# One program for attention and FFN: three FFN chunks ahead of the last output projection, TensorE transposes in a slotted prologue, first K/V statistics one period later

## The edit

- The two program blocks become one; there is no barrier between them. Tiles of stage B's first work (`wr`, `lnT`, `xnT`, `hact`, `gb` and statistics) move out of stage B; the large ones lie in the same memory as `xT`, which is free once the last query projection is done. PSUM is shared by name in both stages.
- In attention steps 56 to 61, GpSimd loads the first six weight blocks, and steps 57 to 61 load, measure and normalize the first four tiles of stage B; DMA transposes them after that. TensorE computes three gate/up chunks before the last output projection, ScalarE and VectorE finish them.
- Stage B's SyncE and GpSimd streams begin with a wait for the last residual updates and their stores (`stored`).
- The prologue becomes 19 slots of two tiles. Each tile is transposed by eight TensorE transposes into PSUM; ScalarE copies the even ones and VectorE the odd ones into `xT`. K, V and query copies move to ScalarE; the query weights are loaded in eight parts, one per slot.
- The statistics of the first four K/V tiles move from the end of period 5 into the gate/up chunks of period 6, and the last tiles of `B` to later chunks.

```diff
+        big = T("big", [128, 8 * S], BF16)
+        wr = [big[:, i * 2048:(i + 1) * 2048] for i in range(NWR)]
+        lnT, xnT, hact = big[:, 12288:16384], big[:, 16384:20480], big[:, 20480:32768]
...
+        def gate_up_chunk(E, k, m):
+            wl.wait(E, m)
+            for o in (0, 1024):
+                for c in range(8):
+                    i = E.matmul(ps[k % 2][:, o // 2:o // 2 + 512], wr[m % NWR][:, o + c * 128:o + c * 128 + 128],
+                                 lnT[:, c * 512:(c + 1) * 512], start=(c == 0), stop=(c == 7))
+            i.then_inc(gu_ok, 1)
...
-                        E.dma_start_transpose(out=xt_out(t), in_=xn[t % 3][:, :]).then_inc(
-                            tl.count(t, t % 3), 16)
...
 # VectorE, prologue
+                    for u in range(SLOTS):
+                        if 1 <= u <= 16:
+                            negmean(u - 1)
+                        if u < 16:
+                            stats(2 * u)
+                            stats(2 * u + 1)
+                        if 1 <= u <= 16:
+                            E.wait_ge(tr_ok, 2 * u)
+                            E.tensor_copy(xt_out(2 * u - 1), psT[1]).then_inc(xTd_ok, 1)
+                        for h in QHEADS.get(u - 1, ()):
+                            qnorm(h, psS)
+                        if u >= 4 and u % 2 == 0:
+                            knorm((u - 4) // 2)
...
 # ScalarE, prologue
+                    for u in range(SLOTS):
+                        if 1 <= u <= 16:
+                            apply(2 * u - 2)
+                            apply(2 * u - 1)
+                        for h in QHEADS.get(u - 1, ()):
+                            qout(h)
+                        if 1 <= u <= 16:
+                            E.wait_ge(tr_ok, 2 * u - 1)
+                            E.activation(xt_out(2 * u - 2), psT[0], AF.Identity, bias=0.0, scale=1.0).then_inc(xTa_ok, 1)
+                        if u < 16:
+                            istd(u)
+                        if u >= 3 and u % 2:
+                            kout((u - 3) // 2)
+                        if u >= 4 and u % 2 == 0:
+                            vout((u - 4) // 2)
...
 # TensorE, prologue
+                    def turn(t):
+                        E.wait_ge(ap_ok, t + 1)
+                        if t >= 2:
+                            E.wait_ge(xTd_ok if t % 2 else xTa_ok, t // 2)
                         for c in range(8):
+                            i = E.transpose(psT[t % 2][:, c * 128:(c + 1) * 128], xn[t % 3][:, c * 128:(c + 1) * 128],
+                                            ident[:, :])
+                        i.then_inc(tr_ok, 1)
...
 # TensorE, end of the attention
                     E.wait_ge(exp_ok, 1024)
+                    for i in range(4):
+                        tl0.wait(E, i)
+                    for k in range(3):
+                        if k == 2:
+                            E.wait_ge(h_ok, 1)
+                        gate_up_chunk(E, k, k)
                     E.wait_ge(o_ok, 4 * NQ * NH)
...
+                        yproj(n, ylast[g % 4], range(NH))
...
+                def stored(E):
+                    E.wait_ge(res_ok, 2 * NT)
+                    for t in range(NT - 4, NT):
+                        xs.wait(E, t)
...
 # VectorE, stage B, period 6
+                            if p == 6:
+                                if hc < 4:
+                                    xstats("1", hc)
+                                if hc == 5:
+                                    negmean("1", 0, 4, 1)
+                                    ones_plus(0)
+                                if hc in (10, 12, 14, 16):
+                                    xstats("B", 28 + (hc - 10) // 2)
...
-                        if p == 5:
-                            for t in range(4):
-                                xstats("1", t)
-                            negmean("1", 0, 4, 1)
-                            ones_plus(0)
```

More of the change, by code:

```diff
@@ L42 @@
 NDA = len(DVE_T) + 4
+SLOTS = 19
+QHEADS = {u: (u - 7,) for u in range(7, 15)}
 NB0 = 10
@@ L133, in stage_a @@
                 negc = [TA(f"negc{i}", [128, 1], F32) for i in range(2)]
[L134 to L137, removed]
+                psL = ps[0:2]
+                psO = [ps[2][:, 0:512], ps[2][:, 512:1024]]
+                psS, psF = ps[3][:, 0:512], ps[3][:, 512:1024]
+                ylast = [psF, psS, psO[0], psO[1]]
+                xq = [pq_sb[:, i * 1024:(i + 1) * 1024] for i in range(4)]
+                psT = [psL[1][:, i * 512:(i + 1) * 512].bitcast(BF16) for i in range(2)]
                 const_ok = sem("a_const")
@@ L141, in stage_a @@
                 pkv_ok = sem("a_pkv")
-                pq_ok = sem("a_pq")
+                pql = Slots([sem(f"a_pq{i}") for i in range(2)])
                 po_ok = sem("a_po")
@@ L145, in stage_a @@
                 xs = Slots([sem(f"a_xs{i}") for i in range(NXB)])
-                tl = Slots([sem(f"a_tr{i}") for i in range(3)])
+                tr_ok = sem("a_tr")
+                xTa_ok = sem("a_xTa")
+                xTd_ok = sem("a_xTd")
                 bn_ok = sem("a_bn")
@@ L193, in sync @@
                         xload(t)
[L194 to L197, removed]
-                        E.dma_start_transpose(out=xt_out(t), in_=xn[t % 3][:, :]).then_inc(
-                            tl.count(t, t % 3), 16)
+                    for t in range(NXB - 1, NT):
+                        xload(t)
                     for b in range(NQ):
@@ L213, in sync @@
                                 xs.count(t, tt), 16)
-                    for t in range(NT - 4, NT):
-                        xs.wait(E, t)
+                            if b == NQ - 2 and tt == 2:
+                                for i in range(4):
+                                    E.wait_ge(ap0_ok, i + 1)
+                                    E.dma_start_transpose(
+                                        out=bass.AP(big, 12288 + i * 128, [[8 * S, 128], [512, 8], [1, 128]]),
+                                        in_=xq[i]).then_inc(tl0.count(i, i), 16)
                 def gpsimd(E):
@@ L228, in gpsimd, with ksquare @@
                     E.iota(posi[:, :], pattern=[[128, NT]], base=1, channel_multiplier=1).then_inc(pos_ok, 1)
[L230 removed]
+                    def ksquare(b, heads):
                         E.wait_ge(k_ok, b + 1)
@@ L243, in qsquare @@
                             E.wait_ge(qn_ps, n)
-                        E.wait_ge(kn_ps, min(n + 3, NQ))
+                        E.wait_ge(kn_ps, blocks)
                         src = Q_all[b % 2][:, h * 512:(h + 1) * 512]
                         E.tensor_tensor(sq[:, :], src, src, ALU.mult).then_inc(qsq_ok, 1)
[L248 to L253, removed]
+                    heads = 0
+                    for u in range(3, SLOTS):
+                        for h in QHEADS.get(u - 1, ()):
+                            qsquare(h, (u - 2) // 2)
+                            heads += 1
+                        if u % 2:
+                            ksquare((u - 3) // 2, heads)
+                        if u < 11:
+                            E.wait_ge(ap_ok, 2 * u - 2)
+                            if u >= 5:
+                                pql.wait(E, u - 5)
+                            h = slice((u - 3) * 1024, (u - 2) * 1024)
+                            E.dma_start(pq_sb[:, h], dpq[:, h]).then_inc(pql.count(u - 3, u % 2), 16)
                     E.dma_start(poT[:, :], dpo[:, :]).then_inc(po_ok, 16)
@@ L454, in vector @@
                         split(n)
+                        if n in (NQ * NH - 7, NQ * NH - 6):
+                            for t in range(2 * (n - NQ * NH + 7), 2 * (n - NQ * NH + 8)):
+                                x1l.wait(E, t)
+                                q = bns[t % 2]
+                                if t >= 2:
+                                    E.wait_ge(mvB_ok, t - 1)
+                                E.bn_stats(q[:, 0:6], x1v[t][:, 0:512])
+                                E.bn_stats(q[:, 6:12], x1v[t][:, 512:1024]).then_inc(bn0_ok, 1)
+                                E.wait_ge(bn0_ok, t + 1)
+                                E.bn_aggr(mvB[:, 2 * t:2 * t + 2], q[:, :]).then_inc(mvB_ok, 1)
+                        if n == NQ * NH - 4:
+                            E.wait_ge(rstdB_ok, 1)
+                            E.scalar_tensor_tensor(nmrB[:, 0:4], mvB[:, 0:8:2], -1.0, rstdB[:, 0:4],
+                                                   ALU.mult, ALU.mult).then_inc(nmrB_ok, 1)
                     yout(NQ * NH - NH - 1, psF[:, :])
@@ L473, in vout, with qout @@
                                      bias=0.0, scale=1.0).then_inc(v_ok, 1)
[L475 to L483, removed]
+                    def qout(h):
+                        E.wait_ge(qps_ok, h + 1)
+                        E.activation(Q_all[0][:, h * 512:(h + 1) * 512], psO[h % 2][:, :], AF.Identity,
```

(103 more changed lines are left out.)

246 lines of the change are left out of this document (133 added, 113 removed).

## The program it belongs to

```python
def attn_a(x, proj_q, proj_k, proj_v, proj_o):       # 8 query heads, one K and V head of 128
    Q = einsum('bnd,hdk->bhnk', x, proj_q)
    K = einsum('bmd,dk->bmk', x, proj_k)
    V = einsum('bmd,dv->bmv', x, proj_v)
    weights = softmax(einsum('bhnk,bmk->bhnm', Q, K), axis=-1)
    O = einsum('bhnm,bmv->bhnv', weights, V)
    return einsum('bhnv,hdv->bnd', O, proj_o)

def ffn(x, w_gate, w_up, w_down):                    # hidden 3072, int32 weights / 127
    h = silu(x @ wg.T) * (x @ wu.T)
    return h @ wd.T

# attn_b: keys and values by two 1024x1024 products, quaternion binding, running sum over
# the rows, unbinding, layernorm, one 1024x1024 product
x = x + attn_a(layernorm(x), ...)
x = x + ffn(layernorm(x), ...)
x = x + attn_b(layernorm(x), ...)
x = x + ffn(layernorm(x), ...)
```

## The kernel as it stood

| what | value |
|---|---|
| time, median of 2 runs | 4387.18 us (4255.67 to 4518.68) |
| profiled execution | 3894.13 us, span of its slowest core 3892.5 us |
| TensorE busy | 3689.0 us, 95% |
| VectorE busy | 1958.3 us, 50% |
| ScalarE busy | 1689.2 us, 43% |
| GpSimd busy | 1145.1 us, 29% |
| moved by DMA | 563.23 MB, mean 145 GB/s |
| exponentials (L514) | 745 instructions of 1113 ns, 805.9 us |
| gate and up matmuls (L1205) | 380 ns each as shown, overlapping; 725.1 + 723.0 us |

### Its profile

One profiled execution on the slowest core, in us unless ns is written; L12 is line 12 of the kernel. 1 busy time (PEld: TensorE's weight loads), 2 busy tenths in 40 slices (PEclk: granted clock), 3 DMA queues, 4 the chain that ended last, 5 costly groups with the idle time before them and its releaser, 6 DMA issues.

```text
span 3892.5 us, 57896 instructions; the slowest of 8 cores (3865.3 to 3892.5 us)
## 1 busy us (share of the span) xinstructions
PE 3689.0 (95%) x17748; PEld 1619.5 (42%) x18104; DVE 1958.3 (50%) x2886; ACT 1689.2 (43%) x1873; POOL 1145.1 (29%) x1353
## 2 busy tenths in 40 slices
PE   2699999999999968999999999999999999999999
PEld 1333444444444323444444444444444444444444
DVE  4466666666666652222222225565656555565531
ACT  3498888888888842111221121222213122232220
POOL 0376666666666631111111111110101010110111
PEclk8799999999999989999999999999999999999999
DMA  9511313130000025887777665667767675666685
GB/s 217 113 34 28 69 36 71 33 71 34 18 34 17 34 95 178 244 238 202 219 227 230 198 199 177 173 185 173 212 176 210 194 191 170 168 200 174 189 201 156
DMA packets 328553, 563.23 MB, mean 145 GB/s; under 512 B 186816, under 2 KB 186816, under 8 KB 325696
## 3 DMA queue, kind: packets, MB, share of 16 engines
q0 software_dynamic: 90176, 332.97, 31.3%
q1 hardware_dynamic: 238080, 226.54, 21.4%
HBM read 480.78 MB, written 85.98 MB: 146 GB/s over the span
## 4 chain that ended last, share of the span: by engine, by line
PE 58%; DMA 2%; DVE 1%; issue 1%; SPq 0%; ACT 0%; POOL 0%; DVEq 0%; ACTq 0%; POOLq 0%
PE psG L1205 17%; PE psU L1205 17%; PE psG L1225 7%; PE psU L1225 7%; PE psX L1257 6%; PE psX L1244 2%; PE psX L1274 1%; DMA wr<-wgu 1%; DMA lnT<-xn 1%; PE psX L1284 0%; PE psX L1277 0%; DMA xb<-x2s 0%; DMA y<-xr 0%; DMA xb<-x1s 0%; SPq L827 0%
## 5 line engine op out<-in xcount | busy, mean ns | idle before, releaser
L514 ACT ACTIVATE PT<-psL,negc 128x1024 bf16<-128x1024 f32 x745 | 805.9, 1113 | 99.5 <-PE psL L587 95.9
L1205 PE MATMUL psG<-lnT,wr 128*128 128x512 bf16 x3010 | 725.1, 381 | 54.7 <-DMA lnT<-xn 38.0
L1205 PE MATMUL psU<-lnT,wr 128*128 128x512 bf16 x3011 | 723.0, 380 | 3.2
L1051 DVE SCALAR_TENSOR_TENSOR hact<-psU,gb 128x512 bf16<-128x512 f32 x384 | 265.6, 692 | 801.5 <-ACT gb L1154 801.5
L914 POOL DMA_DIRECT2D wr<-wgu x384 | 202.7, 528 | 1546.4 <-PE psU L1205 929.8
L1154 ACT ACTIVATE gb<-psG 128x512 bf16<-128x512 f32 x384 | 229.4, 597 | 974.7 <-PE psU L1205 974.4
L587 PE MATMUL psL<-Q_all,K_fm 128*128 128x512 bf16 x1983 | 597.3, 380 | 27.1 <-ACT PT L514 13.5
L274 POOL TENSOR_TENSOR xa<-xa,PT 128x512 f32<-128x512 f32 x420 | 484.8, 1154 | 82.1 <-ACT PT L514 33.8
L1205 PEld LDWEIGHTS psG<-lnT,wr 128*128 128x128 bf16 x3072 | 300.1, 98 | 420.4 <-issue 64.5
L1205 PEld LDWEIGHTS psU<-lnT,wr 128*128 128x128 bf16 x3072 | 301.6, 98 | 365.7 <-issue 5.7
L602 PE MATMUL psO<-PT,Vt 128*128 128x512 bf16 x1447 | 434.7, 380 | 2.3
(11 more groups left out here) (164 smaller groups left out, 4004.9 us busy)
## 6 DMA issues: line engine op xcount, KB each, us to landing
wr<-wgu POOLq DMA_DIRECT2D x384, 512.0 KB, 5.1
wr<-wd POOLq DMA_DIRECT2D x192, 512.0 KB, 5.6
xa<-x SPq DMA_DIRECT2D x64, 512.0 KB, 6.3
xb<-x2s SPq DMA_DIRECT2D x64, 512.0 KB, 10.0
x1s<-xa SPq DMA_DIRECT2D x32, 512.0 KB, 3.6
xb<-x1s SPq DMA_DIRECT2D x32, 512.0 KB, 12.1
xr<-x1s SPq DMA_DIRECT2D x64, 256.0 KB, 8.4
x2s<-xr SPq DMA_DIRECT2D x64, 256.0 KB, 6.2
```

The source lines that it names most:

```text
L514: E.activation(PT[e % NPT][:, :], psL[e % 2][:, :], AF.Exp, bias=negc[b % 2][:, :], scale=1.0).then_inc(exp_ok, 1)
L1051: E.scalar_tensor_tensor(hact[:, hc * 512:(hc + 1) * 512], psU[k % 2][:, :], S127, gb[k % 2][:, :], ALU.mult, ALU.mult).then_inc(h_ok, 1)
L1205: i = E.matmul(ps[:, :], wr[m % NWR][:, o + c * 128:o + c * 128 + 128], lnT[:, c * 512:(c + 1) * 512], start=(c == 0), stop=(c == 7))
```

## On the chip

Run time went down by 2.3%.

The changed kernel took 3793.7 us in the median of 11 runs (3790.41 to 4415.59), the kernel before 4147.32 us in the median of 10 (3880.72 to 4557.98). The ratio is 0.9767, with a 95% interval of 0.9748 to 0.9786: 2.3% faster.

What follows compares the result with a forecast made beforehand. TensorE was taken to set the time outside three short stretches, with DMA limiting the prologue. Gains of 40 + 42 + 9 - 2 = 89 us came off the timed runs' median: 4387 - 89 = 4298 us, range 4150 to 4430.

Steps and rivals of the forecast that it cites:

- the level: Whole kernel: the 89 us gain is taken from the timed runs' median, 4387 us, giving 4298 us.
- gain of 89 us: Whole kernel: 40 from the prologue, 42 from the boundary, 9 from period 5, less 2 in the last attention heads.
- a gain of over 2%: Whole kernel: chance 0.56 of faster by over 2%, against 0.37 within 2% and 0.07 slower.
- Prologue: Start of the kernel: DMA is the limit; without DMA transposes, exponentials start at 124 us instead of about 164, gaining 40.
- 98 us of transfers: Prologue: 16.8 MB of x and 5.2 MB of weights stay in the queues, 98 us at 225 GB/s.
- Attention steps: Last attention heads: the work inserted there costs back 2 us.
- Boundary: Around the last output projection: filled idle gaps and less slow clock, minus a remaining wait, net gain 42 us.
- 10 and 31 us of idle time: Boundary: TensorE's idle 10.29 us before the last output projection and 30.74 us after it are won.
- the late seventh weight block: Boundary: it waits for stores some 14 us after the projection; chunks 4 to 6 cover 10, leaving 4 us idle.
- 5 us of slow clock: Boundary: slow first matmuls after the gap, 3.57 and 3.00 us per eight against 1.89; 5 us are won.
- Period 5: Residual-update wait of 8.8 us goes as the first statistics move under the gate chunks; gain 9 us.

## Looking back

### Why the prediction was right about the gain and wrong about the time

- **The step that failed is the level.** The forecast took its gain of 89 us from 4387 us, the median of the two timed runs it had, and said 4298 us with a range of 4150 to 4430 us. The changed kernel took 3793.7 us. The page of the kernel before had a profiled execution of 3894.13 us, 362 us below the lower of the two runs, and that was the kernel's own level: further runs of it gave 3880.72, 3884.68 and 3887.35 us. The excess belongs to single executions and not to the kernel: in another run of the kernel before, of 4253.48 us, four cores took 3868 to 3880 us at a granted clock of 0.985 to 0.986 and the other four 4208 to 4252 us at 0.888 to 0.893. Had the 89 us been taken from 3894, the forecast would have read 3805 us.
- **Direction and size.** The forecast put 0.56 on a gain of over 2%. The ratio is 0.9767 (0.9748 to 0.9786), and in the mean of the eight cores of the two traces the gain is 88.5 us. That the sum came out at 89 is partly luck: its errors cancel, as the terms show.
- **The main cause** is that TensorE starts earlier and is not left without inputs: the first logits start at 119.3 us where they started at 158.3 (39.0 us), the attention steps then take 3.9 us less, and the time from the last denominator matmul to the last gate/up matmul shrinks by 45.6 us, from 2420.0 to 2374.4.
- **Prologue: forecast 40, measured 39.0, but not for the reason given.** The forecast held that the 32 DMA transposes filled the queues and that the rest followed from the bytes that stay, 22 MB at 225 GB/s. With DMA transposes put back into the new slots the first logits came at 135.6 us, so the transposer is worth 16.3 us. With TensorE transposes kept and only the query heads of the first block put back late, they came at 134.0 us: 14.7 us are the order of that work. In the kernel before, the last K projection started 21.0 us ahead of the first logits on core 1, since three heads and their norms came behind it one by one; in the changed kernel it is 5.6 us. The two add up to 31.0 of the 39.0 us; the other 8 were not tested, nor whether the two act apart from each other. The queues were not the new limit, as the forecast had them: their share was 0.77 to 0.80 from 20 to 80 us and 0.35 from 80 to 100. TensorE waited 39.0 us for normalized tiles, VectorE 25.7 us for TensorE's transposes, ScalarE 20.5 us for VectorE's normalizing terms, and the loads of `x` 75.6 us for ScalarE to free a buffer (core 1). This ring took 6.4 us per slot of two tiles (ScalarE began slots seven apart at 61.23 and 105.95 us), and the forecast's 98 us of transfers are 6.1 us per slot: that the two lie close is luck. The 98 us are also too many by the profile's own count, which has ten weight loads of 256 KB, 2.6 MB, where the forecast put 5.2; by that count the same rate gives 86 us.
- **Attention steps: forecast 2 us lost, measured 3.9 gained.** The 2 us are there: the last of the eight blocks of steps, which holds the inserted loads and statistics, took 153.2 us against 151.1 before, and 151.1 again when the inputs were made late. What the forecast put at nothing is the rest of the steps, almost 6 us less. Half of it is the first block, 149.1 us against 152.0: on core 1 its first 10 us had a granted clock of 0.66 in the kernel before and 1.00 in the changed one, and with the query heads put back late 0.66 again and 151.7 us for the block. The other 3 us were not explained.
- **Boundary: forecast 42, measured 35.8** (mean of the cores, from the last denominator matmul to the last weight load of the twelfth gate/up chunk: 99.6 against 63.8 us). The forecast added 10 and 31 us of idle time, took off 4 us for the late seventh weight block, and added 5 us of slow clock. Measured in the same way, TensorE was idle 10.0 and 29.7 us before and 0.7 and 5.2 us after, a gain of 33.8, and 2.0 us are left for the clock. So the clock is the term most out of size: part of the slow matmuls were not gone but stood behind the wait for the seventh weight block, where one stretch of 10 us had a granted clock of 0.66. Nor are the three chunks worth the 10 us gap that they fill. With the chunks put behind the output projection the kernel was only 1.1 us longer in the trace and 3.6 us over several executions: 10 us of idle time came back, but the wait for the seventh weight block and the slow clock after it went away. What pays is that the inputs are ready: making them late as well cost 25.2 us more, nearly all in one wait, 24.4 us in the mean. The missing barrier is not what pays: put back alone, it cost 1.90 us of idle time on core 4, and cores 4 to 7 ended at 3781.3 us in the mean against 3787.3. Loading the first weight blocks early was not tested by itself. Here the Trainium skill, in "TensorE: Matmul & The Clock Gate", Part 1, says that the array falls to half clock when it is idle. The trace agrees: 64 matmuls of the output projection took 15.91 us after 10.02 us of idle time and 13.98 us without it, and from 1372 to 1382 us, where the gap ends, core 1 had a granted clock of 0.63 with the chunks behind and 1.00 with the chunks ahead.
- **Period 5: forecast 9, measured 10.6.** With the statistics of the first four K/V tiles put back between the two down halves of period 5, the kernel was 9.7 us longer in the trace and 11.8 us over several executions, with a wait of 12.6 us for a residual update on core 4 where the changed kernel has 0.4.

### What to carry to other kernels

Check the level before the difference: where a profiled execution and the timed runs lie over 1% apart, look at the clock and span of each core, and take a gain in microseconds from an execution in which no die lost clock. At a boundary between two stages, ask first which chain delivers the next stage's inputs: starting it early was worth 25 us here, removing the barrier nothing, and filling the remaining gap with work borrowed from the next stage only 3 to 4 of 10 us, because the borrowed work had been covering the next load. In a prologue, look at what stands between the last tile and the first step of the main loop; serial leftovers there (4.3 us a head) cost about as much as the transfers. And test a limit by a run before trusting a sum that fits: here the bytes gave the right time for a prologue that waited on three engines in a ring.

### What the runs showed of the hardware that was not expected

- The low clock comes by die and by execution. Eight of twelve listed runs of the changed kernel have all eight cores at 0.996 to 0.999; in the other four the cores of die 1 stand at 0.834 to 0.948 and take 3960 to 4414 us, while die 0 stays at 3778 to 3791. It is not always the same die: in one run with the query heads late it was die 0, at 0.879 to 0.885. The Trainium skill, in "TensorE: Matmul & The Clock Gate", Part 1, says that a die is held at 13/16 of full clock, 0.81, once three of its cores run dense matmuls. The lowest mean granted clock listed for any run here is close to that, 0.807 to 0.809 on die 1 in a run of the kernel before of 4611.6 us; but of the changed kernel only two runs (0.834 to 0.843) come near it, and with TensorE busy for 98% of the profiled span most runs stay above 0.99, so for this kernel the measurement decides against budgeting that clock.
- A single trace is not enough for differences of a few microseconds, even with every core at full clock. With the DMA transposes put back, the traced execution had a mean span of 3801.1 us, 13.7 us above the changed kernel's although its first logits came 16.3 us later; its two other executions had 3805.4 and 3806.2 us. In its trace stage B is 5.1 us shorter than in the changed kernel's (2369.3 against 2374.4 us), of which 3.5 us lie in the first two periods. What shortens it was not found.
